# A fused attention and mixture-of-experts layer: the engines' batch loops written out as straight code

**Profile.** How to read it: one execution, slowest core, us unless ns; L and a number is a source line. 1 busy time by engine, 2 the same in 40 slices (tenths; PEclk the granted TensorE clock), 3 DMA queues, 4 the chain that set the end, 5 groups by cost and what they waited for, 6 DMA issues and landing times.

```text
span 2160.3 us, 31763 instructions
## 1 busy us (share of the span) xinstructions
PE 1944.1 (90%) x9200; PEld 1039.4 (48%) x9200; DVE 1376.3 (64%) x4293; ACT 824.8 (38%) x1714; POOL 345.0 (16%) x647
## 2 busy tenths in 40 slices
PE   6868899999999999999999999999999989999896
PEld 4343445536364453645455353553635445364555
DVE  7457564766857476675767657675585856767354
ACT  2433534262433425244342543426243352533410
POOL 3224013101320014100131011310122001410000
PEclk9577889999998999999999898999999998999998
DMA  5004002110030102101021010311003010110302
GB/s 178 2 20 157 1 2 98 41 41 11 7 142 1 52 1 89 60 2 51 2 89 59 10 42 2 109 40 41 12 2 115 33 51 1 70 69 2 127 10 98
DMA packets 23089, 104.69 MB, mean 48 GB/s; under 512 B 3312, under 2 KB 14192, under 8 KB 18288
## 3 DMA queue, kind: packets, MB, share of 16 engines
q1 hardware_dynamic: 21168, 89.81, 11.4%
q0 software_dynamic: 1728, 12.58, 1.5%
HBM read 84.56 MB, written 16.78 MB: 47 GB/s over the span
## 4 chain that ended last, share of the span: by engine, by line
PE 64%; DVE 17%; issue 14%; ACT 3%; POOL 1%; DVEq 0%; DMA 0%; SPq 0%; ACTq 0%; POOLq 0%
PE fb L741 14%; PE fb L719 10%; PE ot L691 9%; PE sm L649 8%; PE st L677 4%; DVE negmax L1035 3%; PE dn L617 3%; PE st L617 2%; PE st L633 2%; PE sm L677 2%; DVE acc L1228 2%; DVE sm L1032 2%; PE dn L659 1%; PE ot L617 1%; PE dn L703 1%
## 5 line engine op out<-in xcount | busy, mean ns | idle before, releaser
L538 ACT ACTIVATE probs<-st 128x512 f32<-128x512 f32 (+3 forms) x832 | 397.7, 506 | 388.2 <-PE st L677 383.5
L741 PE MATMUL fb<-w_r,h_r 128*128 128x512 f32 x1536 | 451.0, 430 | 24.7 <-DVE acc L1228 13.3
L649 PE MATMUL sm<-k_t,q_t 48*128 48x512 f32 (+3 forms) x864 | 329.1, 469 | 69.1 <-DVE negmax L1032 28.5
L741 PEld LDWEIGHTS fb<-w_r,h_r 128*128 128x128 f32 x1536 | 282.3, 197 | 137.7 <-issue 69.7
L1035 DVE TENSOR_REDUCE negmax<-sm 128x1 f32<-128x512 f32 x416 | 270.3, 686 | 105.9 <-PE sm L649 105.6
L677 PE MATMUL st<-q_t,k_t 64*128 64x512 f32 (+3 forms) x832 | 310.3, 460 | 16.6 <-ACT probs L538 16.3
L649 PEld LDWEIGHTS sm<-k_t,q_t 48*128 48x128 f32 x864 | 148.3, 201 | 365.8 <-DVE negmax L1032 181.0
L719 PE MATMUL fb<-xn_t,wup_s 128*128 128x512 f32 x512 | 303.3, 691 | 2.2 <-DVE sg L1206 2.0
L1032 DVE CUSTOM_DVE_ANT_0 sm<-sm,mask_qk 128x384 f32<-128x384 f32 (+1 forms) x448 | 203.9, 463 | 140.2 <-PE sm L649 137.7
L691 PE MATMUL ot<-probs,v_s 128*32 128x512 f32 (+3 forms) x2048 | 254.7, 537 | 2.3 <-POOL probs L441 2.3
L402 POOL TENSOR_TENSOR stack<-rot,stack 128x256 fp32r<-128x256 f32 x64 | 49.6, 775 | 1089.9 <-ACT stack L474 1089.9
(11 more groups left out here) (163 smaller groups left out, 2450.0 us busy)
## 6 DMA issues: line engine op xcount, KB each, us to landing
w_r<-w_parts SPq DMA_DIRECT2D x32, 2048.0 KB, 7.9
w_parts<-w_r POOLq DMA_DIRECT2D x4, 2048.0 KB, 8.8
x_s<-in_L_attn_query SPq DMA_DIRECT2D x8, 512.0 KB, 4.9
h_s<-in_L_ffn_W_experts POOLq DMA_DIRECT2D x8, 512.0 KB, 6.0
q_t<-rot_b SPq DMA_DIRECT2D x256, 4.0 KB
x_kept<-o_s SPq DMA_DIRECT2D x8, 512.0 KB, 3.0
xa<-x_kept SPq DMA_DIRECT2D x8, 512.0 KB, 3.7
out<-acc SPq DMA_DIRECT2D x8, 512.0 KB, 12.8
```

The source lines that it names most:

```text
L538: nc.scalar.activation(probs[:, n % PSLOTS, 0:hi - lo], score_bank(m)[:, 0:hi - lo], ACT.Exp, scale=float(D) ** -0.5).then_inc(s_ex, 1)
L649: mm(max_bank(w, a)[:, 0:hi - lo], q_t[r:r + MROW, b, t * P:(t + 1) * P], k_t[r:r + MROW, b, lo:hi], start=True, stop=True).then_inc(s_sm, 1)
L741: last = mm(fb[q % 2][:, :], h_r[:, h, m, rows], w2_r[:, k % 2, w, m, :], start=(m == 0 and n == 0), stop=(m == NH - 1 and n == 2))
```

**Starting point.**

| | us |
|---|---|
| median of 3 runs | 2171.25 |
| lowest and highest | 2167.96, 2177.17 |
| the profiled execution's own time | 2162.3 |
| its span in the trace | 2160.3 |

**Task.**

```python
def attn(query):                      # 16 heads of 16, rotary q and k, causal window of 250
    scores = where(mask, q @ k.T * D ** -0.5, min)
    return (softmax(scores) @ v) @ out_proj_w.T

def ffn(src):
    q, k, v = rope(src @ Wq), rope(src @ Wk_c @ Wk), src @ Wv_c @ Wv
    x = rmsnorm(src + softmax(q @ k.T / 4) @ v @ Wo, norm1_w)
    shared = swiglu(x @ W_shared_in) @ W_shared_out
    # the better of 2 groups, then the top 2 of its 4 experts, give w[:, e]
    h = swiglu(x @ W1_shared)
    routed = sum(h @ W2_experts[e] * w[:, e:e + 1] for e in range(8))
    return rmsnorm(x + shared + routed, norm2_w)

x = x + layernorm(attn(layernorm(x)))
x = x + layernorm(ffn(layernorm(x)))
```

**Patch.** The five loops over the middle batches become Python loops, so each engine's program holds the body once for every batch, one behind the other, and every wait in it is for a constant. The order of the work and the waits are as before.

```diff
@@ SyncE
             batch(1, 0, None, True)
-            with sp.Fori(2, B - 1) as i:
+            for i in range(2, B - 1):
                 batch(i, i - 1, i - 2, True)
@@ GpSimd
-            with pool.Fori(1, B) as i:
+            for i in range(1, B):
                 low_parts(i, 0)
                 mask_probs(i, i - 1)
                 low_parts(i, 1)
@@ ScalarE
-            with act.Fori(1, B) as i:
+            for i in range(1, B):
                 batch(i, i - 1)
@@ TensorE
-            with pe.Fori(2, B) as i:
+            for i in range(2, B):
                 batch(i, i - 1, i - 2)
@@ VectorE
-            with dve.Fori(2, B - 1) as i:
+            for i in range(2, B - 1):
                 count_anew()
                 batch(i, i - 1, i - 2, True)
```

**Forecast.** TensorE was taken to set the pace inside a batch. Five turns at 4.1 us, 20.5 us, came off 2171.25 us, with nothing for constant waits, giving 2151 us, 8 in 10 between 2141 and 2163.

**After the run.** Run time went down by 1.1%.

The change took the time from 2170.18 us to 2144.61 us, medians of four runs each; the ratio is 0.9887 with a 95% interval of 0.9856 to 0.9917, that is 18 to 31 us less. The profiled execution took 2144.11 us, with a span of 2142.3 us, 18.0 us less than that of the kernel before.

What follows compares the result with a forecast made beforehand.

Steps and rivals of the forecast that it cites:

- its sum: Whole kernel: five turns into later batches at 4.1 us each, 20.5 us less, from 2171.25 to 2150.8 us.
- The size of a turn, 4.1 us: TensorE, last output projection to next batch's first projection: 7.6 us at a loop turn, 3.5 us entering batch 2.
- both turns have to go: At batch entry VectorE idles 4.32 us and finishes just in time; removing only its turn would free nothing.
- constant waits are worth nothing: Waits in the batches: constants given nothing; TensorE idles 17.9 us in straight batch 1, about 19 in a looped batch.
- the other engines' turns are worth nothing: Loop turns of ScalarE and GpSimd: they lie under other waits, so no gain was counted for them.
- The way to the slower side: Five batches after a turn: busier TensorE lowers the granted clock, 29 us outweighs 20.5, time 2180 us; slower given 0.05.

**Why the prediction was right, and where its sum was thin.**

**The main cause.** At each turn of its loop, the branch from the end of the body back to its top, TensorE stood idle for 2.0 to 2.5 us and VectorE for 3.3 to 4.3 us, at a place where both were on the path to the next batch's q and k. The author reads both as waits for the code at the top of the loop. Writing the two loops out removed that: with them alone written out the kernel took 17.8 ± 2.6 us less, and with all five 18.4 ± 3.3 us. These two figures and the others with an error are at an equal granted clock: they come from a fit over 67 runs in which 0.01 of mean granted clock goes with 15.8 us.

**That it is a wait, read as one for code, and not the loop's instructions.** With the loops kept and a hint instruction at their top for the branch at the end, TensorE's gap vanished, VectorE's fell from at most 4.3 to at most 0.96 us, and the kernel took 16.6 ± 3.3 us less at an equal clock. TensorE's compare-and-branch took 3.43 to 3.92 us at each turn before and 0.35 to 0.40 us with the hint. The trace has the packets beside it: at each turn before, a 16 KB packet of instructions set out on q8 0.6 to 1.2 us after the output projections, and TensorE went on 1.5 to 1.6 us after it had landed. In straight code, and with the hint, no packet falls there. That this is a fetch of the code at the branch's target is the author's reading of these times. For VectorE no packet could be told apart, and its compare-and-branch took 0.06 to 0.08 us with and without the hint, so its part rests on the hint's effect. In straight code neither idle time is there.

**The size of a turn, 4.1 us.** The prediction took it by comparing TensorE's entry into the loop, from straight code, with its first turn. This held: from the end of a batch's output projections to the first projection of the next it took 7.6 us before the change and 3.5 us after, and the five turns together gave 20.0 us where 20.5 was forecast. The comparison was good because it took the whole stretch. Counting only the 2.0 us of idle time would have found half: of the rest, 1.2 to 1.5 us came from the granted clock, which fell over the twelve expert matmuls behind the gap at four of the five turns (0.62 to 0.69 over them, 4.2 to 4.6 us in place of 3.06). The prediction saw these matmuls spread out and did not say why. There is some luck in the sum: it was taken on TensorE's first projection, while the batch waits for VectorE's rotation of q and k behind it. Over the five turns that moved by 20.8 us, nearly the same.

**That both turns have to go.** The prediction said that VectorE, idle at its own turn, comes to the rotation just in time, so that removing its turn alone frees nothing and both have to go. Writing out TensorE's loop alone gave +0.2 ± 2.4 us at an equal clock, with VectorE's rotation still 10.0 to 10.2 us after the output projections at VectorE's four turns. Writing out VectorE's alone gave -3.7 ± 2.2 us. The forecast for the second, nothing, was a little off: TensorE's turn costs 2.3 to 2.9 us where the clock stays up, and the rotation then began at 7.8 to 8.3 us and not at 10.

**What the rotation gains and the time does not.** Over the five turns of the profiled runs the rotation began 20.8 us sooner with all loops written out, 20.9 with TensorE's and VectorE's, 17.6 with the hint, 6.7 with VectorE's alone and 4.0 with TensorE's alone. The times at an equal clock fell by 18.4, 17.8, 16.6, 3.7 and -0.2 us. The order is nearly the same, and each time is 1 to 4 us short of its rotation, with errors of 2 to 4 us; what takes that back was not found.

**That constant waits are worth nothing.** The change also turns waits for counts worked out from a register into waits for constants, and the prediction put that at nothing. This held: straight code whose waits still used a register's value had the whole gain, 18.1 ± 3.9 us less at an equal clock, and the rotation began 6.07 us after the output projections instead of 5.90.

**That the other engines' turns are worth nothing.** The prediction held that ScalarE's and GpSimd's turns lie under other waits. This held: with their loops and SyncE's kept, the gain was 17.8 us against 18.4 with all five written out, a difference well inside the errors.

**The way to the slower side, a lower clock from a busier TensorE.** The prediction gave it a small chance. It did not come: the mean granted clock was 0.921 in the four runs after and 0.918 in 29 runs of before. That a lower clock goes with a longer time, which the prediction took from batches 3 and 4 (5.8 us for 0.02 of clock), is real, though, and it moves single runs by more than the turns do: the 29 runs of the kernel before lay between 2151.67 us at a clock of 0.928 and 2189.05 us at 0.907.

**The size of the gain.** The kernel took 25.6 us less by the medians, where the forecast was 20.5 us less. The profiled pair gave 18.0 us and the comparison at an equal clock 18.4. The clock after was 0.003 higher, worth 5 us at 15.8 us for 0.01. The falls behind four turns, gone with the change, may be part of that 0.003: in the profiled run of before, 0.62 to 0.69 over windows of 4.0 to 4.4 us comes to about 0.003 of the mean over 2160 us. But the profiled runs of before and after both had a mean of 0.922, and the mean clock of the variants went from 0.913 to 0.926, so the runs do not tell how much is the change and how much chance.

**What to carry to other kernels.**

A hardware loop's turn was not free here: it put TensorE's first projection 2.7 to 4.4 us later than straight code did. Compare the same stretch of work where the loop is entered and where it turns (3.5 and 7.6 us here), on every engine that meets there, since one engine's gap hid another's: writing out one loop alone gave +0.2 ± 2.4 us (TensorE's) and -3.7 ± 2.2 us (VectorE's), both together -17.8 ± 2.6 us. Where program size matters, a hint for the loop's branch gave nearly all of what writing the loops out gave, 16.6 us of 18.4. The sign to look for is a packet of kind "instruction" that lands inside an engine's gap, as at all five turns of TensorE's loop before. Before a difference of one per cent is explained, set the granted clocks of the runs side by side: 0.01 of clock went with 15.8 us here, 0.7% of the time.

**What was not expected of the hardware.**

- An idle time of 2.0 to 2.5 us on TensorE was followed by a fall of the granted clock at four of five turns before (0.62 to 0.69 over the next 4.0 to 4.4 us), and at one of five with VectorE's loop alone written out (0.50 over 5.3 us, the twelve matmuls 5.48 us in place of 3.06).
- VectorE stood idle for 3.3 to 4.3 us at a turn and TensorE for 2.0 to 2.5 us, and a hint took all of TensorE's but left VectorE 0.89 to 0.96 us.
- At every turn of TensorE's loop in the kernel before, a 16 KB packet of instructions took 0.9 to 1.3 us, and TensorE went on 1.5 to 1.6 us after it had landed.
- 0.01 of mean granted clock went with 15.8 us of time over 67 runs of seven kernels.
